# Attention group 0: two more products for each score tile, written to a bank that nobody reads yet

**Trace summary.** The page is one execution under the profiler, slowest core; times in us unless marked ns, Lnnn a source line. Parts: engine busy times, 40 slices in busy tenths (PEclk is TensorE's granted clock), DMA queues, the critical chain, the costliest instruction groups (busy, mean ns, idle before and its releaser), DMA issues.

```text
span 1518.2 us, 20453 instructions
## 1 busy us (share of the span) xinstructions
PE 1461.9 (96%) x6816; PEld 1016.0 (67%) x6816; DVE 1057.8 (70%) x1993; ACT 774.7 (51%) x1675; POOL 491.3 (32%) x544
## 2 busy tenths in 40 slices
PE   6899999999999999999999998999999989999998
PEld 3455555555555554478888887777777768888886
DVE  6778888888888888444554546788888884544444
ACT  2668888777778878722122123655555542121210
POOL 4566666666664330200110103333333320101010
PEclk9689999999999999999999999999999989999999
DMA  9977776676666552252000001000001014000000
GB/s 285 123 126 117 116 138 105 105 133 106 105 105 113 70 67 33 70 224 74 1 1 1 0 1 56 28 1 1 1 1 42 1 41 174 28 0 28 1 28 28
DMA packets 64984, 101.71 MB, mean 67 GB/s; under 512 B 5588, under 2 KB 26844, under 8 KB 64880
## 3 DMA queue, kind: packets, MB, share of 16 engines
q1 hardware_dynamic: 64448, 99.62, 32.2%
q10 hardware_dynamic: 432, 0.79, 0.3%
HBM read 48.59 MB, written 13.63 MB: 41 GB/s over the span
## 4 chain that ended last, share of the span: by engine, by line
PE 82%; DVE 8%; DMA 4%; ACT 2%; issue 1%; SPq 1%; POOL 0%; ACTq 0%; DVEq 0%
PE bank L1259 23%; PE bank L1275 11%; PE bank L577 7%; PE bank L1562 5%; PE bank L478 5%; PE bank L487 4%; PE bank L497 4%; PE bank L525 3%; PE bank L537 3%; PE bank L553 3%; PE bank L1522 3%; PE bank L1524 3%; PE bank L1523 3%; DVE att_E L964 2%; DMA ring_q<-halves 2%
## 5 line engine op out<-in xcount | busy, mean ns | idle before, releaser
L1335 ACT ACTIVATE ffn_h<-bank,col 128x512 f32<-128x512 f32 x96 | 66.2, 690 | 398.3 <-PE bank L1259 398.3
L1373 DVE SCALAR_TENSOR_TENSOR ffn_h<-bank,col,ffn_h 128x512 f32<-128x512 f32 x96 | 72.1, 751 | 258.6 <-PE bank L1259 258.6
L808 ACT ACTIVATE att_PT<-bank,coef 128x512 f32<-128x512 f32 x256 | 174.4, 684 | 64.6 <-PE bank L553 63.4
L1198 POOL TENSOR_TENSOR X<-X,ffn_N 128x512 f32<-128x512 f32 x28 | 35.5, 1294 | 487.8 <-DVE ffn_N L1364 487.8
L964 DVE SCALAR_TENSOR_TENSOR att_E<-bank,att_nmax,att_E 128x512 f32<-128x512 f32 x256 | 189.6, 741 | 3.0 <-ACT att_E L766 2.4
L893 DVE TENSOR_REDUCE att_nmax<-bank 128x1 f32<-128x512 f32 x256 | 174.3, 681 | 10.9 <-PE bank L525 10.5
L766 ACT ACTIVATE att_E<-bank,att_nmax 128x512 f32<-128x512 f32 x256 | 175.2, 685 | 7.0 <-DVE att_nmax L893 6.9
L537 PE MATMUL bank<-att_Ds,ring_q 96*128 96x512 f32 x256 | 170.4, 666 | 6.2 <-DVE att_Ab L959 3.4
L478 PE MATMUL bank<-X,wreg 128*128 128x512 f32 x256 | 136.4, 623 | 0.8 <-ACT X L737 0.8
L583 PE MATMUL bank<-att_PT,ones 128*32 128x512 f32 x512 | 134.7, 605 | 0.0
L577 PE MATMUL bank<-att_PT,wreg 128*32 128x512 f32 x512 | 134.7, 605 | 0.0
(11 more groups left out here) (239 smaller groups left out, 3419.2 us busy)
## 6 DMA issues: line engine op xcount, KB each, us to landing
ring_k<-halves SPq DMA_DIRECT2D x48, 256.0 KB, 5.8
att_Ds<-halves SPq DMA_DIRECT2D x48, 256.0 KB, 5.9
ring_q<-halves SPq DMA_DIRECT2D x45, 256.0 KB, 10.2
ffn_q<-wreg SPq DMA_DIRECT2D x36, 256.0 KB, 10.7
ffn_wf<-ffn_q SPq DMA_DIRECT2D x12, 768.0 KB, 8.0
X<-x SPq DMA_DIRECT2D x8, 1024.0 KB, 5.6
out<-X SPq DMA_DIRECT2D x16, 256.0 KB, 2.0
wreg<-w_gate SPq DMA_DIRECT2D x12, 256.0 KB, 3.0
```

Source lines behind the costliest of these rows:

```text
L808: act.activation(ph["PT"][:, m % NPT, :], prob_bank(m)[:, :], ACT.Exp, scale=coef[:, C_A:C_A + 1]).then_inc(ph["prob"], 1)
```

**Starting point.**

| What | us or share |
|---|---|
| the profiled execution: its time, its span | 1520.05, 1518.2 |
| TensorE (PE) busy, share of the span | 1461.9, 96% |
| VectorE (DVE), ScalarE (ACT), GpSimd (POOL) busy | 1057.8, 774.7, 491.3 |
| granted TensorE clock over the span | 0.982 of full speed |
| granted clock 38 to 50, 50 to 60, 60 to 70, 70 to 76 us | 0.59, 0.50, 0.80, 1.00 |
| granted clock 76 to 82, 82 to 90, 90 to 100 us | 0.63, 0.64, 0.83 |
| L525, score product, mean of one of 256 | 0.424 |
| L537, difference product, mean of one of 256 | 0.666 |
| L964, VectorE's entropy term, mean of one of 256 | 0.741 |

**Task.**

```python
q, k, v = proj(Wq, bq), proj(Wk, bk), proj(Wv, bv)      # 16 heads of 32
scores = einsum('bhqd,bhkd->bhqk', q, k) / sqrt(32)
logp = log_softmax(scores)
entropy = -sum(exp(logp) * logp)                        # per query
smoothness = -abs(scores[..., 1:] - scores[..., :-1]).mean(-1)
scores = scores - truth_penalty + balance(entropy) + order_bonus + justice(mean - scores) + harmony(smoothness)
attn = softmax(scores)
out = einsum('bhqk,bhkd->bhqd', attn, v) @ Wo.T + bo
```

**Change tried.** In each of the first 16 steps, behind the difference product of tile n, the score product of tile n is issued twice more, into bank 5. Nothing reads the result. No instruction signals on it, and only the first waits, for the last reader of the start-up sums in that bank.

```diff
+                    def repeat(n):
+                        g, i = divmod(n, GT)
+                        h, t = divmod(i, TT)
+                        if n == 0:
+                            pe.wait_ge(ph["stat_read"], 4)
+                        for _ in range(2):
+                            pe.matmul(bank[VSUM][:, :], ph["Qs"][0:KSTK, g % 3, h, t * P:(t + 1) * P],
+                                      ph["Ks"][0:KSTK, g % 3, h, :], start=True, stop=True)
...
                         if n < NS:
                             difference(n)
+                        if n < GT:
+                            repeat(n)
                         if 0 <= m + 1 < NS:
                             probability(m + 1)
```

**Forecast.** Where the change acts, the prediction took ScalarE's exponential, VectorE's passes and finally a transfer to bound, not TensorE. Its sum, -5 x 0.5 + 0.5, was about -2 us; it predicted 1519.5 us, range 1514.5 to 1524.5.

**Effect.** Change in run time: -0.23%.

The kernel takes 1518.68 us, the median of 13 runs (1515.62 to 1520.99); the kernel before, in the same sessions, 1522.2 us (13 runs, 1519.26 to 1527.22). The ratio is 0.9977 with a 95% interval of 0.9969 to 0.9985: about 3.5 us faster, or 0.23%.

What follows compares the result with a forecast made beforehand.

Steps and rivals of the forecast that it cites:

- the transfer still sets the end of the group: End of group 0: the untouched transfer, 59.26 to 74.76 us, still sets the end; the added products cost 0 to 1 us.
- the denser work raises the clock earlier: First tiles of group 0: clock up some ten microseconds earlier; two projection tiles at half clock give back about 2 us.
- the last score before the hole comes 1 to 2 us later, inside the idle time: End of group 0: the group's last score comes 1 to 2 us later, within TensorE's 2.20 us idle before 77.22 us.
- a hole of about 1 us stays, so that the clock is kept with half a chance: Before 77.22 us: the idle shrinks to about 1 us, so the clock may not fall; given half a chance.
- the term of 5 us: Value and statistics products up to 88 us: gain of up to 5 us, entered in the sum as -5 x 0.5.
- the stretch behind would shrink by up to 5 us: Behind the idle, up to 88 us: value and statistics products, dense at 0.50 clock, would shrink by up to 5 us.
- later work is bound by TensorE, so most of the gain reaches the end: After the value and statistics products: TensorE bounds later work, so most of the up to 5 us would reach the end.
- The way to the other side: Group 0: clock falls again, projections at half clock, group some 4 us late, 2.2 hidden, hole stays: 1525 us; slower 0.05.

**Why the forecast was right, and where one of its steps missed.**

The forecast was 1519.5 us, a gain of about 2 us; measured were 1518.68 us and a gain of 3.5 us. The main cause of the gain is the clock behind one hole. Group 0 of the attention ends on a transfer of split key differences. VectorE waits for it and then has some passes to do, and TensorE stood idle 2.20 us until it could start the 19th score product. (Scores are counted from the start of attention; this is the first behind the hole.) When TensorE went on, its clock was soon 0.50 of full speed (1.2 GHz), and the work up to the 22nd score, statistics and value products of three tiles, took 11.10 us. With the two repeats per tile TensorE is idle 0.20 us there, the clock stays at 1.00 (2.4 GHz), and the same work takes 6.41 us, and 6.43 us in a second profiled execution: 4.7 us saved. With no repeats in the tiles and nine products placed in the hole alone, the same stretch took 6.44 us and the kernel 1516.36 us (ratio 0.9970, 0.9958 to 0.9982). With the repeats in the first eight tiles alone the hole was 2.96 us, the stretch took 10.97 us, and the kernel 1520.81 us (ratio 0.9995, 0.9984 to 1.0006), no gain.

Point by point:

- That the transfer still sets the end of the group: right. It took 15.44 us after 15.50, and the 19th score, which waits for it, stood 29.54 and 29.61 us behind the first in two executions with the change, 29.66 and 30.45 us in two without. So the 32 products cost nothing there, where 0 to 1 us was forecast. It need not always be so: in an execution with the same repeats and some more in group 1, the first difference product waited 2.19 us for a transfer of its own, TensorE was then the last to be ready, and the 19th score stood 30.65 us behind the first. Each product cost TensorE 0.43 us at half clock and 0.23 to 0.24 us at full clock.
- That the denser work raises the clock earlier: right. Counted from the first score, it rose after about 12 and 8 us in two executions with the change, 16 and 18 us without. With the early repeats alone this brought nothing in the trace and in the median, since what is won ahead of the transfer is waited for at its end. In the whole change it makes room for the later repeats: with the repeats in the last eight tiles alone, the 19th score stood 30.75 us behind the first, 1.2 us later than with all of them.
- That the last score before the hole comes 1 to 2 us later, inside the idle time: right. This 18th score stood 79.16 - 51.81 = 27.35 us behind the first, before 73.50 - 47.56 = 25.94: 1.4 us later (0.6 us in the second pair, 27.42 after 26.79).
- That a hole of about 1 us stays, so that the clock is kept with half a chance: this is the step that missed. Already by the forecast's own 1 to 2 us the hole would be 0.2 to 1.2 us. Two repeats of 0.24 us then follow the last difference, so 2.20 - 1.4 - 0.48 leaves 0.3 us, and 0.20 us was measured. I left the last tile's own repeats out. The clock was kept in both profiled executions, so the term of 5 us should have stood nearly whole in the sum instead of half.
- That the stretch behind would shrink by up to 5 us: right, 4.7 us.
- That later work is bound by TensorE, so most of the gain reaches the end: right. From the first score to a small transpose in the next group it was 72.53 and 72.79 us with the change, 76.74 and 78.29 us before, 4 to 6 us less; behind that transpose every kernel took 1393.8 to 1394.4 us. The median of the timed runs shows 3.5 us, within an interval of about 2.3 to 4.7 us. Where the 1.2 us between 4.7 and 3.5 go is open. The mean granted clock of the 23 timed runs of the change was 0.984 to 0.990, with 0.987 and 0.990 in the two profiled ones, and whether the clock was lost behind the hole in a few of them is not known.
- The way to the other side, a clock that falls back in the first, partly idle tiles: it did not come about in either profiled execution. Its price was wrong as well: a group 4 us late with 2.2 us of it hidden costs 1.8 us, which makes 1523.7 us from 1521.85 and not 1525, and a delay that hides in the hole also fills it.

That the number came so close is partly luck. It is the mean of two outcomes, about 1522 us with the clock lost and about 1517 us with it kept, and only the second came about in the two traces. Had its terms been those of the two traces, 4.7 us won and nothing paid, the forecast would have been a gain of 4.7 us, and the measured one would be 1.2 us short of it. The forecast's own sum, 2 us off 1521.85, makes 1519.9 us, and 1519.5 was stated.

The fall itself came a little after TensorE had gone on. Worked out as an estimate from the granted clock of the windows of two microseconds (0.90, 0.71 and 0.78), it came 0.4 and 1.4 us behind the start of the 19th score in two executions of the kernel before, and 1.3 us behind it with the repeats in the first eight tiles. The idle times ahead were 2.20, 2.13 and 2.96 us. The Trainium skill, "TensorE: Matmul & The Clock Gate", in its section "HAM oscillation — how this bites in real kernels", tells of products that wait for a transfer between bursts, in its case some 3 to 5 us, and start again at the low clock. This trace agrees only in part: the work behind the hole ran at 0.50, but the idle time was 2.20 us, and the first product behind it, 0.50 us in the records as where the clock was kept, still had the high clock.

The same page of the Trainium skill, in its section "Wait — 56ns, not 53.3ns?", gives start-to-start times of 426.7 ns for 512 columns at the low clock and 215.7 ns at the high one. Here the low value is 0.43 us and the high one 0.23 to 0.24 us, so the trace agrees at the low clock and is a little above at the high one.

**What to carry to other kernels.**

Where TensorE waits for something that it can't hasten, work that has no use can pay if it keeps the clock for dense work behind the wait: nine products in one hole of 2.2 us brought as much as 32 spread over the group. In both kernels the last of it ended within 0.2 us of the wait's end; smaller fills were not tried. A hole's remainder is worked out with every added product in it, the last tile's too. And where the start of a stage moves by microseconds between executions, compare between landmarks of the same instruction, not from the start of the span.

**What the runs showed of the hardware.**

- The first score began between 46.15 and 52.40 us in eight profiled executions, and twice with the same kernel at 51.81 and 46.23 us, each time released by the transfer that stacks the queries. From the transpose of group 1 on, the rest was 1393.8 to 1394.4 us in all eight. So nearly all the spread of the timed runs (3 to 11 us within a kernel) can come from the first 130 us.
- The clock fell not in the hole but behind it, 0.4 to 1.4 us after TensorE had gone on, in the three executions with a hole of 2.13 to 2.96 us.
- The clock also fell where no single hole was long. After the 22nd score, with the change, TensorE was busy 1.16 us of 2 with gaps of 0.55 us and less, and the clock was down at about 91 us; with three products more in each of four tiles it stayed at 1.00. That fall costs about a microsecond, and it stands in the kernel before too, at about 95 us.
- The clock fell once while the records show no idle time. With the repeats in the last eight tiles alone, TensorE was busy 2.00 us of 2 in the stretches from 82 to 86 us, with weight loads 1.95 and 1.96 us of them, and the granted clock was 1.00 in the first and 0.76 in the second, and then 0.50. The products there are of 4 and of 128 columns, with a few of 512. In four other executions the same products kept the full clock; what decides between them is not settled here.
